# The last layer norm of a decoder layer: in parts of twelve and four row tiles, with four output transfers

## The diff under test

The halves become a part of twelve tiles (six additions) and a part of four (two additions). Of the last four tiles ScalarE applies the norm to two, and VectorE to the other two, by (x - mean) x rstd, with a semaphore of its own (`last_out`). The output leaves in four transfers of 512 KB, one for each block; the fourth waits for both engines.

```diff
-ME_SEMS = ("dve_steps", "iota_ready", ...
+ME_SEMS = ("last_out", "dve_steps", "iota_ready", ...
...
-        TO = NT // 2
+        FIRST_OUT = NT - TB
...
-            for n in range(NT // TO):
-                sp.wait_ge(m["final"], UP + (n + 1) * TO)
-                sp.dma_start(out.rearrange("b (i p) d -> p (b i) d", p=P)[:, n * TO:(n + 1) * TO, :], X[:, n * TO:(n + 1) * TO, :]).then_inc(m["stored"], 16)
-            sp.wait_ge(m["stored"], 16 * (NT // TO))
+            for n in range(NB):
+                t0, t1 = n * TB, (n + 1) * TB
+                if n < NB - 1:
+                    sp.wait_ge(m["final"], UP + t1)
+                else:
+                    sp.wait_ge(m["final"], UP + t1 - TB // 2)
+                    sp.wait_ge(m["last_out"], UP + TB // 2)
+                sp.dma_start(out.rearrange("b (i p) d -> p (b i) d", p=P)[:, t0:t1, :], X[:, t0:t1, :]).then_inc(m["stored"], 16)
+            sp.wait_ge(m["stored"], 16 * NB)
...
-            for t in range(NT):
-                act.wait_ge(m["out_ready"], UP + t // TO + 1)
+            for t in range(NT - TB // 2):
+                act.wait_ge(m["out_ready"], UP + t // FIRST_OUT + 1)
                 nc.scalar.activation(X[:, t, :], X[:, t, :], ACT.Identity, bias=shift[:, t:t + 1], scale=rstd[:, t:t + 1]).then_inc(m["final"], 1)
...
-            for half in range(NT // TO):
-                t0 = half * TO
-                for n in range(t0 // TB, (t0 + TO) // TB):
+            for part, (t0, t1) in enumerate(((0, FIRST_OUT), (FIRST_OUT, NT))):
+                for n in range(t0 // TB, t1 // TB):
                     x = X[:, n * TB:(n + 1) * TB, :]
                     for j in range(2):
                         dve.wait_ge(y_loaded[2 * n + j], 16)
                         ch.step(nc.vector.tensor_tensor(x, x, y_in[j][:, n * TB:(n + 1) * TB, :], ALU.add))
-                r = rstd[:, t0:t0 + TO]
-                layer_norm_stats(nc, ch, xs[t0:t0 + TO], st, mv, r, tmp, 1e-5)
-                nc.vector.scalar_tensor_tensor(shift[:, t0:t0 + TO], mv[:, 0:TO, 0], -1.0, r, ALU.mult, ALU.mult).then_inc(m["out_ready"], 1)
-                dve.wait_ge(m["out_ready"], UP + half + 1)
+                r = rstd[:, t0:t1]
+                layer_norm_stats(nc, ch, xs[t0:t1], st, mv, r, tmp, 1e-5)
+                nc.vector.scalar_tensor_tensor(shift[:, t0:t1], mv[:, 0:t1 - t0, 0], -1.0, r, ALU.mult, ALU.mult).then_inc(m["out_ready"], 1)
+                dve.wait_ge(m["out_ready"], UP + part + 1)
+            for t in range(NT - TB // 2, NT):
+                n = t - FIRST_OUT
+                nc.vector.tensor_scalar(X[:, t, :], X[:, t, :], mv[:, n, 0:1], rstd[:, t:t + 1], ALU.subtract, ALU.mult).then_inc(m["last_out"], 1)
```

More of the change, by code:

```diff
@@ L1587 @@
 NX = 6
-ME_SEMS = ("dve_steps", "iota_ready", "masks_ready", "xn_ready", "tp_full", "tp_free", "lg_full", "diff_ready",
+ME_SEMS = ("last_out", "dve_steps", "iota_ready", "masks_ready", "xn_ready", "tp_full", "tp_free", "lg_full", "diff_ready",
            "ediff_ready", "scaled", "copied", "chosen", "ranked", "slots_ready", "tiles_ready", "x2_added", "x_turned", "t_ready", "h_full", "silu_ready",
```

## What the kernel has to compute

```python
def _layernorm(x, axis=-1, eps=1e-05):
    m = jnp.mean(x, axis=axis, keepdims=True)
    v = jnp.var(x, axis=axis, keepdims=True)
    return (x - m) / jnp.sqrt(v + eps)
...
    x = x + _moe(_rmsnorm(x, g2), gate_w, w1, w2)    # two of eight experts for each row
    return x
...
x = _layernorm(x + _L0_ffn_ref(x, ...), axis=-1)
```

## Baseline

| | |
|---|---|
| three runs | 1829.18, 1829.31, 1831.19 us; median 1829.31 us |
| the profiled execution | 1830.25 us; its span 1828.5 us |
| busy share of the span: PE, DVE, ACT, POOL | 84%, 62%, 46%, 14% |
| granted TensorE clock, mean | 0.928 of full speed |

### Profiler output for the unedited kernel

How to read it: one execution, slowest core, us unless ns; L and a number is a source line. 1 busy time by engine, 2 the same in 40 slices (tenths; PEclk the granted TensorE clock), 3 DMA queues, 4 the chain that set the end, 5 groups by cost and what they waited for, 6 DMA issues and landing times. The chain is left out here.

```text
span 1828.5 us, 24621 instructions
## 1 busy us (share of the span) xinstructions
PE 1539.2 (84%) x8650; PEld 919.9 (50%) x8650; DVE 1135.8 (62%) x2071; ACT 833.8 (46%) x1447; POOL 261.5 (14%) x233
## 2 busy tenths in 40 slices
PE   3687865999999999999999998867999996249991
PEld 2455434454446445464445553355666664227761
DVE  4545465778775796757976678747778885301114
ACT  1455533544553445535454454415767763113332
POOL 3100000221121211211111211110000000432220
PEclk9999987999999999999999999977999998569996
DMA  3100002000100001000000000043000004322214
GB/s 118 46 1 1 1 1 61 1 13 13 35 13 7 7 13 36 13 6 13 7 13 13 7 13 7 19 115 65 2 1 1 1 1 155 120 78 65 64 58 149
DMA packets 63255, 61.74 MB, mean 34 GB/s; under 512 B 20544, under 2 KB 54336, under 8 KB 62880
## 3 DMA queue, kind: packets, MB, share of 16 engines
q1 hardware_dynamic: 59728, 50.83, 9.6%
q0 software_dynamic: 3408, 9.34, 1.4%
HBM read 41.21 MB, written 18.81 MB: 33 GB/s over the span
## 5 line engine op out<-in xcount | busy, mean ns | idle before, releaser
L1073 DVE TENSOR_SCALAR xa_ex<-xa_ex 128x1024 f32<-128x1024 f32 x256 | 183.2, 716 | 181.9 <-ACT xa_ex L960 180.7
L960 ACT ACTIVATE xa_ex<-xa_p_s 128x1024 f32<-128x1024 f32 x256 | 261.0, 1022 | 45.6 <-PE xa_p_s L818 45.3
L818 PE MATMUL xa_p_s<-xa_qT,xa_kT 64*128 64x512 f32 x1024 | 255.9, 617 | 10.2 <-ACT xa_kT L915 5.7
L829 PE MATMUL xa_p_o<-xa_ex,xa_kv 128*64 128x512 f32 x1024 | 251.2, 609 | 13.5 <-DVE xa_ex L1073 13.5
L1082 DVE TENSOR_TENSOR xa_acc<-xa_acc,xa_ex 128x1024 f32<-128x1024 f32 x192 | 256.1, 1334 | 6.6
L908 ACT ACTIVATE xa_kv<-xa_p_bg 128x512 f32<-128x512 f32 x128 | 77.0, 602 | 232.2 <-PE xa_p_bg L768 232.0
L757 POOL TENSOR_TENSOR xa_kv<-xa_t 128x256 f32<-128x256 f32 x64 | 67.2, 1050 | 725.1 <-DVE xa_t L989 725.1
L829 PEld LDWEIGHTS xa_p_o<-xa_ex,xa_kv 128*64 128x64 f32 x1024 | 61.4, 136 | 186.3 <-issue 149.2
L818 PEld LDWEIGHTS xa_p_s<-xa_qT,xa_kT 64*128 64x128 f32 x1024 | 87.1, 186 | 117.3 <-issue 59.2
L1460 ACT ACTIVATE la_prob<-la_p_s,la_nmx 128x512 f32<-128x512 f32 (+3 forms) x256 | 118.0, 534 | 35.1 <-DVE la_nmx L1557 34.0
L768 PE MATMUL xa_p_bg<-xw_wkv_hi,xa_cT_hi 128*128 128x256 f32 x512 | 114.1, 304 | 7.7 <-ACT xa_cT L902 4.1
(11 more groups left out here) (290 smaller groups left out, 2564.0 us busy)
## 6 DMA issues: line engine op xcount, KB each, us to landing
xa_rcp<-xa_inverse_rows SPq DMA_DIRECT2D x62, 128.0 KB, 2.9
rows<-la_blank SPq DMA_DIRECT2D x39, 129.0 KB, 5.2
me_xt<-rows SPq DMA_DIRECT2D x39, 129.0 KB, 2.1
xw_cx<-in_ctx SPq DMA_DIRECT2D x4, 1024.0 KB, 5.4
me_w1s<-in_L_ffn_w SPq DMA_DIRECT2D x8, 512.0 KB, 10.5
me_w2s<-in_L_ffn_w SPq DMA_DIRECT2D x8, 512.0 KB, 10.2
me_w1s<-routed SPq DMA_DIRECT2D x8, 512.0 KB, 7.8
xw_cx<-in_L_xattn_Wkv SPq DMA_DIRECT2D x4, 512.0 KB, 5.3
```

Source lines behind the costliest of these rows:

```text
L818: last = nc.tensor.matmul(p_s[:, u % 2, j, :], kT[rows, p % 2, c * P:(c + 1) * P], qT[rows, p % 2, :], start=True, stop=True)
L829: last = nc.tensor.matmul(p_o[j * XD:(j + 1) * XD, :], kv[:, p % 2, c, P + j * XD:P + (j + 1) * XD], ex[:, u % 4, j, :], start=(c == 0), s ...
L960: nc.scalar.activation(ex[:, u % 4, :, :], p_s[:, u % 2, :, :], ACT.Exp, scale=XD ** -0.5).then_inc(m["exp_ready"], 1)
L1073: nc.vector.tensor_scalar(e, e, LO, HI, ALU.max, ALU.min).then_inc(m["clipped"], 1)
```

## Measured

| | before | after |
|---|---|---|
| median of 20 runs each | 1830.77 us | 1826.18 us |
| lowest to highest | 1827.76 to 1835.14 us | 1819.07 to 1830.02 us |
| the profiled execution; its span | 1830.25 us; 1828.5 us | 1825.93 us; 1824.1 us |

A forecast was written before the change was run, and what follows sets the result against it. The last 32 us were taken as one chain of VectorE, ScalarE and transfer that sets the end; 2.4 us (ScalarE ending earlier) + 1.5 us (last transfer) = 3.9 us gave 1825.4 us, range 1824.2 to 1827.0 us.

The forecast's parts named there:

- A shorter tail behind the last dependent step of VectorE: Last stage: ScalarE, with two last tiles, ends at 1821.2 where it ended at 1823.64; 2.4 us gained.
- The first part comes later: Last stage: two more additions (3.0 us) and statistics of four more tiles (1.7 us); ready about 1813.2, not 1808.52.
- The second part comes half a microsecond later than before: Last stage on VectorE: two additions 2.5 us, statistics 1.7 us, small dependent steps 2.65 us; ends at 1820.1.
- the statistics of four tiles: Second part on VectorE: 1.7 us, where eight tiles ran from 1813.52 to 1816.95.
- the small steps behind them: Second part: the dependent chain after the statistics takes 2.65 us and hardly depends on the width.
- ScalarE does not fall behind: Last stage: ScalarE finishes twelve tiles in 6.1 us, at 1819.3, so it starts its two last ones at once.
- VectorE's two tiles: Last four tiles: VectorE's two, at 0.41 us each, end earlier than ScalarE's two.
- The last transfer: Output at the end: half the bytes at 350 GB/s, 1.5 us less of the 4.4 us.
- The way to the other side: Output: four transfers in succession at 4.4 us each, the fourth landing at 1832.9; about 1834 us; slower given 0.03.

## Looking back

### Why the prediction was right

The main cause of the gain is the last stage: from the first addition of routed rows to the end of the span it took 31.8 us before and takes 27.85 us with the change, and the forecast had been 3.9 us less. A shorter tail behind the last dependent step of VectorE gave 2.44 us of it (ScalarE ends 24.50 us after the first addition, not 26.94), and a last transfer of half the bytes the rest. Every term of the forecast held to within 0.2 us.

- **The first part comes later.** Two more additions at the pace of the loads and four more tiles of statistics were to make it ready 16.5 us after the first addition; it was ready after 1812.71 - 1796.25 = 16.46 us.
- **The second part comes half a microsecond later than before, but leaves less behind it.** It was to be ready 23.4 us after the first addition and was at 23.41; before it was at 1819.60 - 1796.70 = 22.9. Small errors met in that: the statistics of four tiles, put at 1.7 us, took 1.9 (1815.19 to 1817.09), and the small steps behind them, put at 2.65, a little less. The gain is not there: the dependent chain of 13 small steps took 2.57 us at four tiles (1817.09 to 1819.66), against 2.61 at eight before, so a narrower part saves only additions and statistics. The gain lies behind it, where ScalarE has two tiles left (1.09 us) and not eight (4.04 us). With the parts of twelve and four tiles as the only change (ScalarE taking all of the last four tiles, two transfers of 1 MB), the stage took 30.37 us, 1.43 less than before; with the last tiles shared as well it took 29.42, 0.95 less again.
- **ScalarE does not fall behind.** Its twelve tiles were to take 6.1 us and took 6.00, and it then stood idle for 0.94 us before the second part was ready. So these tiles are not on the path that sets the end, though the forecast had called every step of the stage part of it; its sum did not count them. VectorE's two tiles took 0.74 us against a forecast of 0.82, and ended before ScalarE's.
- **The last transfer.** Half the bytes were to save 1.5 us; 512 KB landed in 2.9 us against 4.4 for 1 MB, and with four transfers as the only change the stage took 30.32 us, 1.48 less. The Trainium skill, "DMA: Bandwidth & Descriptors", section "Anatomy of one DMA", gives about 2.0 us plus the bytes at 436 GB/s, for transfers that GpSimd issues; by that the two sizes would take 3.2 and 4.4 us, 1.2 us apart (an estimate from that page of the Trainium skill). Here SyncE issues them, the trace has 2.9 and 4.4 us, 1.5 us apart, and the bytes move at 350 GB/s.
- **The way to the other side.** The forecast named what would make the kernel slower: four transfers one after another at 4.4 us each. Each landed in 2.9 us, and none waited for the one ahead: the next is handed over 2.0 us later, when the bytes of the one ahead are out (they take 1.5 us). The Trainium skill, "DMA: Bandwidth & Descriptors", section "Rules for kernel authors", advises transfers of 1 MiB or more for the greatest bandwidth. That does not decide here: 512 KB moved at the same 350 GB/s as 1 MB, and the end waits for the last bytes of the last transfer, not for the sum.

That the time came out so close to the forecast is in part luck. The forecast of 1825.4 us took 3.9 us from the median of three runs of before, 1829.31 us; with 20 runs the kernel before has 1830.77 us, 1.46 more, and the changed one 1826.18, which is 4.6 us below it and not 3.9. The two differences partly cancel. By the interval of the ratio the gain is 3.7 to 6.2 us, and the 3.95 us of the traced stage lie in that. Whether the whole gained more than the stage is not settled: the traced spans differ by 4.4 us, and the cause of the 0.45 us ahead of the stage was not found.

### What to carry to other kernels

At the end of a kernel, follow the last chain back and ask how much work hangs behind its last dependent step; make the last part small, as long as what the part ahead leaves to do stays hidden (here ScalarE's 6.00 us for twelve tiles under VectorE's 6.95 us for the second part; no other split was run), share what is left between idle engines, and give the last transfer few bytes. Here such terms added up, and each could be worked out from rows to within 0.2 us. To see one of them, measure from a fixed event of the same trace: in whole times of 1830 us, gains of 1.4 to 2.4 us could not be told from none, though the stage showed each of them.

### What the runs showed of the hardware

The granted clock of TensorE differed between traced executions far ahead of the change, where the work was the same. Stretches of 40 us in latent attention (us, busy time of PE, PEld, DVE, ACT, POOL with counts, granted clock, transfer share, GB/s) in the kernel before:

```profile
1280.00:1320.00 40.00, 37.08 (x329) 25.27 (x333) 34.26 (x64) 29.95 (x64) 0.00 (x0) 0.97 0.01 1
1320.00:1360.00 40.00, 39.94 (x298) 27.56 (x297) 27.46 (x47) 22.88 (x48) 0.00 (x0) 0.86 0.00 1
1360.00:1400.00 40.00, 37.44 (x353) 25.38 (x352) 33.51 (x62) 29.26 (x62) 0.00 (x0) 1.00 0.01 2
```

and in the kernel with the parts of twelve and four tiles as its only change:

```profile
1280.00:1320.00 40.00, 37.07 (x342) 26.04 (x339) 34.35 (x64) 30.13 (x64) 0.00 (x0) 1.00 0.01 1
1320.00:1360.00 40.00, 39.89 (x343) 27.72 (x342) 32.67 (x56) 26.68 (x57) 0.00 (x0) 1.00 0.01 1
1360.00:1400.00 40.00, 37.50 (x340) 25.40 (x340) 32.04 (x59) 28.05 (x60) 0.00 (x0) 0.96 0.01 2
```

Read in single microseconds, the stretch of 0.86 is at two levels: the clock falls to 0.50 (1.2 GHz) near 1318 us and is back at 1.00 (2.4 GHz) near 1331.5 us. Just ahead of the fall TensorE was less busy, for 2.87 of 4 us from 1312 us on. With the parts of twelve and four as the only change it was less busy about there too, for 2.27 of 4 us from 1316 us on, and the clock stayed at 1.00; a shorter fall came later (the 0.96 above). So its busy time there does not tell the two apart. In the stretch from 1320 us the trace holds 298 matmuls against 343 (a few records can be missing from either), and the transposes of the probabilities in latent attention ran over 282.5 us against 278.2.

The changed kernel's trace has the same dip as the one before (0.86), so it is no part of the gain. The kernel with four transfers as its only change has it too (0.84, and 282.6 us); the change with two transfers, and the change with ScalarE alone on the last tiles, have 1.00 in that stretch and 278.2 us. Such a dip goes with 4.3 us in one stage, about as much as the change brought. It did not carry through whole: in the kernel of the second table the first addition of the last stage came only 1.07 us earlier than before, because latent attention began 1.9 us later and the work between it and that addition took 1.3 us longer. How much of the spread between runs such dips make was not measured.
